# Cross-attention with tiles of 64 queries of two heads, fixed buffers for even and odd head pairs, and the output scaling on ScalarE

## The chip, the core and the metric

The kernel runs on one core of a Trainium2 chip. The metric is the device time of one execution in microseconds. The engines are TensorE (PE, its weight loads PEld), VectorE (DVE), ScalarE (ACT), GpSimd (POOL) and SyncE (SP), which issues the transfers.

## The reference

The kernel computes one layer: cross-attention of 16 x 100 = 1600 query rows over 16 x 1444 = 23104 context rows (all queries see all keys; 16 heads of width 16), then a mixture of 16 experts of which 2 are chosen, with a shared expert. Queries, keys, values and the softmax are rounded to 8 bits.

```python
q = fq_sym(heads((layernorm(x) @ Wq + bq) / 4), axis=-1)      # 16 heads x 1600 x 16
k = fq_sym(heads(ctx @ Wk + bk), axis=-1)                     # 16 heads x 23104 x 16
v = fq_sym(heads(ctx @ Wv + bv), axis=keys)
a = fq_unsigned(softmax(q @ k.T), axis=-1)                    # steps of max/255 in each row
x = x + merge(a @ v) @ Wp + bp
x = x + moe(layernorm(x))                                     # 16 experts, top 2, and a shared one
```

## The kernel before

The first stage projects and quantises queries, then the context in 46 blocks, and writes keys (as three bf16 parts, so 48 rows a head and 128 rows for a pair of heads), values and queries to DRAM. The last stage projects the attention's output and runs the experts. Between them lies the attention, which takes most of the time.

The attention goes over 8 pairs of heads and, inside a pair, over 13 tiles of 128 queries (13 x 128 = 1664 rows, of which 1600 are queries). A *round* is one tile; it has two *items*, one for each head of the pair (`hh`). So there are 8 x 13 x 2 = 208 items. One item holds 128 query rows and meets all 23104 keys, in 23 chunks (22 of 1024 keys and one of 576):

- PE computes the scores once for the row maxima (`maxima`, L666: 48 products of 482 or 480 keys an item, into three banks in turn) and once more for the exponentials (`scores`, L676: two halves of a chunk, into one of two double banks). The maxima run one item ahead.
- DVE reduces each of the 48 maxima products (`maximum`, L1075), then takes the maximum of the 48 (`item_max`, L1080) and makes scale and bias of the next item's exponentials (`bias_of`, L1085 and L1087).
- ACT computes the exponential of a chunk into bytes, with the row sum (L889).
- SP turns the bytes by transposing transfers (L407), and POOL widens them to bf16 (`widen`, L513) in four buffers.
- PE multiplies the turned bytes of a chunk by the values (`values`, L685: 8 products with 16 output columns), LP = 9 chunks behind the scores, into bank 7.
- DVE sums the row sums (L1093), inverts (L1097) and, at chunk LP of the next item, scales the finished 16 columns into `OA` (`heads_out`, L1103). PE's first `values` of the next item waits for that (`o_used`).

In every engine the order of the work is written out by hand: one round is unrolled, and the rounds run in loops (`all_rounds`: the first round, a loop over the other 12 tiles, then a loop over the pairs, L250, which holds one round and an inner loop over 12 tiles, L252). Because one body serves all pairs, the addresses of keys and queries (two copies of each in SBUF, for even and odd pairs) come from registers; `copy_of` refreshes two of them every fourth chunk. While one pair is worked on, SP loads the keys of the next pair (12 pieces), its queries, and its values into `VS` (6 pieces, in the first round), and POOL quantises the values block by block into `VN` (`scale_block`, `lift_block`, `round_block`; the first waits for all six pieces). At the start of a pair DVE copies `VN` to `VB` (`take_values`, L1111), and PE's first `values` of the pair waits for the copy (`vb_ok`).

Of the kernel before, what the change touches and what calls it, by code (L numbers as in the profile page):

```python
# [26 lines left out]
P = 128  # L27
# [42 lines left out]
def build(nc, x, ctx, Wq, bq, Wkv, bkv, Wp, bp, gate_w, w_gu, w_dn, s_gu, s_dn, out):  # L70
# [21 lines left out]
    K_STEP = NK // (NT - 1)  # L92
    K_WIDE = NK - (NT - 2) * K_STEP
    KQ_IN = 16 * (NT - 1) + 16
# [4 lines left out]
    assert D == 256 and NC % 2 == 1 and TAIL > BANK and KL % 2 == 0 and NB == 46 and WL <= P and NC > LP + LEAD + 2 and NT > 1  # L99
    VG = -(-NB // NT)  # L100
    VBLK = VG * NT
    NM = PAIRS * NT
# [7 lines left out]
    Qd = nc.dram_tensor("q_parts", [PAIRS, P, NT, 2 * P], BF16, kind="Internal").ap()  # L110

    with ExitStack() as es:
# [11 lines left out]
        VB = sb("VB", [P, VBLK * P], BF16)  # L124
        VN = sb("VN", [P, VBLK * P], BF16)
        VS = sb("VS", [P, max(VBLK * P, 4096)], F32)
        QP = sb("QP", [P, 2 * NT * 2 * P], BF16)
# [5 lines left out]
        NSQ = sb("NSQ", [P, NT * H], F32)  # L133
# [8 lines left out]
        VT = sb("VT", [P, VG * P], F32)  # L142
        svb = sb("svb", [P, D], F32)
        rvb = sb("rvb", [P, D], F32)
        PS = es.enter_context(nc.psum_tensor("PS", [P, 8 * BANK], F32))
# [40 lines left out]
        QAM, QRC = a0.take(H, F32, 4), a0.take(H, F32, 4)  # L186

# [37 lines left out]
        kq_in, vs_in, vs_zero, vq_ok, vb_ok = (sem(n) for n in ("kq_in", "vs_in", "vs_zero", "vq_ok", "vb_ok"))  # L225
# [15 lines left out]
        def next_round(m):  # L241

            return (m + 1) // NT % PAIRS, (m + 1) % NT
# [73 lines left out]
        def _(sp):  # L317
# [23 lines left out]
            with sp.Fori(0, NT) as t:  # L341
                sp.wait_ge(qtc_ok, t * 2 + 2)
                sp.dma_start(Qd[:, :, bass.ds(t, 1), :].rearrange("p r t n -> r p (t n)"),
                             QT.rearrange("r (p n) -> r p n", p=PAIRS)).then_inc(q_out, 16)

# [37 lines left out]
            def load_keys_piece(p, of, i):  # L383

                sp.dma_start(KT[:, bass.ds((p % 2) * NK + i * K_STEP, K_WIDE)],
                             Kd[bass.ds(of, 1), :, bass.ds(i * K_STEP, K_WIDE)].rearrange("a r n -> r (a n)")).then_inc(kq_in, 16)

            def load_queries(p, of):
                sp.dma_start(QP[:, bass.ds((p % 2) * (NT * 2 * P), NT * 2 * P)],
                             Qd[bass.ds(of, 1), :, :, :].rearrange("a r t n -> r (a t n)")).then_inc(kq_in, 16)  # L390
# [19 lines left out]
            def round_(p, t, start):  # L410
                m = p * NT + t
                for k in range(TURNS):
                    if isinstance(t, int) and t == 0:
                        if k == 2:
                            sp.wait_ge(vq_ok, p * (NT * VG) + NT * VG)
                            apart(sp)
                        if 0 <= k - 2 < V_PIECES:
                            load_values_piece((p + 1) % PAIRS, k - 2)
                        if k == 2 + V_PIECES:
                            sp.wait_ge(b_ok, p * (NT * POS) + 1)  # L420
                            apart(sp)
                            load_queries(p + 1, (p + 1) % PAIRS)
                    elif k == 1:
                        sp.wait_ge(kq_in, p * KQ_IN + (t * 16 + 32))
                        apart(sp)
                        load_keys_piece(p + 1, (p + 1) % PAIRS, t - 1)
                    turn_bytes(m, k)
# [10 lines left out]
            sp.wait_ge(vq_ok, (PAIRS + 1) * NT * VG)  # L438
            sp.wait_ge(kq_in, PAIRS * KQ_IN + 32)
# [3 lines left out]
            sp.dma_start(WPS.rearrange("p (c n) -> p c n", c=2), Wp.rearrange("(c p) n -> p c n", p=P)).then_inc(f_in, 16)  # L443
# [25 lines left out]
        def _(pool):  # L469
# [5 lines left out]
            g.then(pool.memset(QN, 0.0))  # L475
            g.then(pool.memset(KN[0], 0.0))
# [40 lines left out]
            def scale_block(p, t, j):  # L517

                n = (p * NT + t) * VG + j
                at = bass.ds(t * (VG * P) + j * P, P)  # L520
                tmp = VT[:, j * P:(j + 1) * P]
                if j == 0:
                    pool.wait_ge(vs_in, p * (16 * V_PIECES) + 32 * V_PIECES)
                    pool.wait_ge(vb_ok, p + 1)
                pool.wait_ge(vq_ok, n + (NT - 1) * VG + 1)
                apart(pool)
                pool.tensor_tensor(tmp.rearrange("w (j n) -> w j n", n=32), VS[:, at].rearrange("w (j n) -> w j n", n=32),  # L527
                                   rvb[:, bass.ds((p + 1) % PAIRS * 32, 32)].unsqueeze(1).to_broadcast([P, 4, 32]),
                                   ALU.mult).then_inc(vt_ok, 1)

            def lift_block(p, t, j):
                n = (p * NT + t) * VG + j
                tmp = VT[:, j * P:(j + 1) * P]
                pool.wait_ge(vt_ok, n * 2 + 1)
# [3 lines left out]
            def round_block(p, t, j):  # L538
                n = (p * NT + t) * VG + j
                pool.wait_ge(vt_ok, n * 2 + 2)  # L540
                apart(pool)
                pool.tensor_tensor(VN[:, bass.ds(t * (VG * P) + j * P, P)], VT[:, j * P:(j + 1) * P],
                                   magic[:, 0:1].to_broadcast([P, P]), ALU.subtract).then_inc(vq_ok, 1)

            def round_(p, t, start):
                m = p * NT + t
                for pos in range(POS):
                    widen(m, pos, start)
                    for j in range(VG):
                        at = LP * 2 + j * ((POS - LP * 2) // VG)  # L550
                        if pos == at:
                            scale_block(p, t, j)
                        if pos == at + 1:
                            lift_block(p, t, j)
                        if pos == at + 2:
                            round_block(p, t, j)
# [4 lines left out]
            pool.wait_ge(vq_ok, (PAIRS + 1) * NT * VG)  # L561
# [7 lines left out]
        def _(pe):  # L569
# [3 lines left out]
            def queries(t):  # L573
# [11 lines left out]
                for k in range(2):  # L585
                    for h in range(8):
                        last = nc.tensor.transpose(bank(6 + k).bitcast(BF16)[:, h * P:h * P + P],
# [66 lines left out]
            near_b, near_a = pe.alloc_register("keys_of_pass_b"), pe.alloc_register("keys_of_pass_a")  # L654

            def copy_of(register, value):

                pe.reg_mov(register, value)
                return pe.snap(register, min_val=0, max_val=NK)

            def maxima(item, kq, i):

                kb, qb = kq
# [3 lines left out]
                                 KT[:, bass.ds(kb + at, n)], start=True, stop=True).then_inc(a_ok, 1)  # L667

            def scores(g, kq, c, s, fresh):

                kb, qb = kq
                if not fresh or c >= 2:
                    pe.wait_ge(r_ok, g - 1)
                for half in range(2):
                    n = BANK if (c < NC - 1 or half == 0) else TAIL - BANK
# [568 lines left out]
```

## Time and profile before

| | |
|---|---|
| median of 3 runs | 7585.21 us (7584.61 to 7585.22) |
| profiled execution | 7585.2 us, its span 7583.4 us |
| first stage, to the first bias | 823.4 us |
| attention, first to last bias | 6026.5 us |
| rest | 733.5 us |

The span is the time from the first to the last instruction; the execution's own time lies 1.8 us above it. Busy time of an engine is the time in which it had an instruction running, register and branch instructions left out. "Idle before" is the time that an engine stood still ahead of an instruction, with what ended it; "issue" means that the profile shows nothing it waited for.

### The profile page before, as it was taken

Reading aid. Unit: us, or ns where it says so; the run is one execution under the profiler, and the core shown is the slowest. Engines: PE = TensorE matmul, PEld = TensorE weight load, DVE = VectorE, ACT = ScalarE, POOL = GpSimd, SP = SyncE. Lnnn points to the kernel's source line nnn. Section 1 sums busy time; section 2 is a strip of 40 time slices with the busy share of each in tenths; the row PEclk is TensorE's granted clock in tenths of the full one; section 3 lists DMA queues with packets and bytes.
Section 4 is the critical chain, followed back from the end, with each engine's and each line's share of the span. In section 5 each row is a group of like instructions: output and inputs, shape, how many; then the busy total and the mean of one; then the engine's idle time right before and its main releaser. Section 6 shows DMA issues by size and latency. Waiting matters only on the chain.

```text
span 7583.4 us, 240693 instructions
## 1 busy us (share of the span) xinstructions
PE 6767.9 (89%) x62198; PEld 3955.8 (52%) x63237; DVE 6634.6 (87%) x12777; ACT 6109.1 (81%) x10587; POOL 5586.4 (74%) x6186
## 2 busy tenths in 40 slices
PE   4897799999998999899989998999899989994999
PEld 2444355555555555555555555555555555552676
DVE  4888899999999999999999999999999999994211
ACT  1443599999999999899999998999899989993222
POOL 0443588988888898889888888888898889881000
PEclk9998899999999999999999999999999999995999
DMA  2555555575557555755575556555655565553000
GB/s 73 166 167 167 114 115 113 114 131 114 113 113 130 113 113 116 126 113 113 116 128 113 114 115 126 113 113 117 126 113 114 115 127 114 116 113 79 3 3 3
DMA packets 2678474, 835.41 MB, mean 110 GB/s; under 512 B 2533398, under 2 KB 2652742, under 8 KB 2678118
## 3 DMA queue, kind: packets, MB, share of 16 engines
q1 hardware_dynamic: 2678246, 832.67, 53.8%
q8 instruction: 106, 1.74, 0.1%
q14 instruction: 122, 1.00, 0.1%
HBM read 125.86 MB, written 79.43 MB: 27 GB/s over the span
## 4 chain that ended last, share of the span: by engine, by line
DVE 34%; issue 29%; PE 16%; ACT 8%; DVEq 2%; ACTq 0%; DMA 0%; POOL 0%; SPq 0%; POOLq 0%
DVE MX L1075 31%; ACT R L889 8%; PE PS L781 4%; PE PS L676 3%; PE PS L666 3%; PE PS L797 3%; PE PS L685 1%; PE PS L789 1%; DVEq L1074 1%; DVE OA L1103 1%; DVE sm L1097 0%; DVEq L1103 0%; DVE BS L1085 0%; DVE BS L1087 0%; PE PS L760 0%
## 5 line engine op out<-in xcount | busy, mean ns | idle before, releaser
L1075 DVE TENSOR_REDUCE MX<-PS 128x1 f32<-128x482 f32 (+1 forms) x10037 | 5781.8, 648 | 155.2 <-PE PS L666 55.6
L889 ACT ACTIVATE R<-PS,BS 128x1024 uint8<-128x1024 f32 (+1 forms) x4784 | 5606.9, 1202 | 376.0 <-PE PS L676 267.2
L513 POOL TENSOR_SCALAR RB<-X 128x1024 bf16<-128x1024 uint8 x4784 | 4929.7, 1047 | 780.8 <-PE PS L685 575.5
L666 PE MATMUL PS<-arena,QP 128*128 (+1 forms) x10037 | 3645.7, 370 | 202.9 <-DVE MX L1075 154.4
L676 PE MATMUL PS<-arena,QP 128*128 x8529 | 2624.1, 379 | 186.0 <-issue 165.2
L685 PEld LDWEIGHTS PS<-VB,RB 128*128 128x128 bf16 x38272 | 1643.3, 96 | 740.8 <-DVEq L1105 173.3
L685 PE MATMUL PS<-VB,RB 128*128 128x16 bf16 x38272 | 1665.9, 170 | 132.8 <-DVEq L1105 101.1
L676 PEld LDWEIGHTS PS<-arena,QP 128*128 (+1 forms) x9568 | 916.9, 96 | 1191.6 <-issue 890.6
L666 PEld LDWEIGHTS PS<-arena,QP 128*128 (+1 forms) x10037 | 961.5, 96 | 968.2 <-issue 431.0
L889 ACT ACTIVATION_READ_ACCUMULATOR R<-PS,BS 128x1 f32 x4784 | 1048.2, 219 | 0.0
L1206 DVE SCALAR_TENSOR_TENSOR VS<-PS,VS 128x176 f32<-128x176 f32 x234 | 93.8, 401 | 418.7 <-ACT VS L915 418.7
L488 POOL TENSOR_TENSOR arena<-arena 128x1024 f32<-128x1024 f32 x46 | 98.1, 2132 | 470.8 <-DVE arena L1030 470.8
L857 ACT ACTIVATE arena<-PS 128x512 bf16<-128x512 bf16 (+1 forms) x368 | 197.9, 587 | 289.8 <-PE PS L625 289.3
L915 ACT ACTIVATE VS<-PS 128x176 f32<-128x176 f32 x234 | 74.2, 317 | 388.9 <-PE PS L781 388.9
L615 PE MATMUL PS<-arena 128*128 128x512 f32 x736 | 332.8, 606 | 2.3 <-DVEq L1011 2.3
L781 PE MATMUL PS<-arena,VS 128*128 (+1 forms) x936 | 317.2, 463 | 12.0 <-DVE VS L1218 10.6
L797 PE MATMUL PS<-arena,VS 88*128 (+1 forms) x936 | 238.6, 379 | 0.0
L615 PEld LDWEIGHTS PS<-arena 128*128 128x128 f32 x736 | 140.9, 197 | 163.0 <-issue 156.8
L781 PEld LDWEIGHTS PS<-arena,VS 128*128 128x128 f32 x936 | 176.7, 191 | 80.8 <-issue 18.5
L625 PE MATMUL PS<-identb,arena 128*128 128x128 bf16 x1472 | 140.8, 226 | 62.5 <-ACT arena L857 39.1
L527 POOL TENSOR_TENSOR VT<-VS,rvb 128x128 f32 (+1 forms) x416 | 190.1, 457 | 0.0
L797 PEld LDWEIGHTS PS<-arena,VS 88*128 88x128 f32 x936 | 159.6, 190 | 13.7
(114 smaller groups left out, 2116.2 us busy)
## 6 DMA issues: line engine op xcount, KB each, us to landing
arena<-k_parts SPq DMA_DIRECT2D x96, 482.2 KB, 3.7
k_parts<-arena SPq DMA_DIRECT2D x45, 1024.0 KB, 6.4
X<-R SPq DMA_TRANSPOSE x2392, 3.1
VS<-v_values SPq DMA_DIRECT2D x45, 576.0 KB, 6.2
arena<-in_ctx SPq DMA_DIRECT2D x45, 512.0 KB, 7.0
v_values<-arena SPq DMA_DIRECT2D x45, 512.0 KB, 3.3
QP<-q_parts SPq DMA_DIRECT2D x9, 832.0 KB, 5.4
q_parts<-VS SPq DMA_DIRECT2D x13, 512.0 KB, 3.2
```

The lines of the kernel that those rows point to most:

```text
L513: pool.tensor_scalar(RB[h][:, :].rearrange("w (b j q) -> w b j q", b=4, j=2), TT[s][:, at:at + CH // 2].bitcast(U8).rearrange("w (b q j) - ...
L527: pool.tensor_tensor(tmp.rearrange("w (j n) -> w j n", n=32), VS[:, at].rearrange("w (j n) -> w j n", n=32), rvb[:, bass.ds((p + 1) % PAIR ...
L615: last = nc.tensor.matmul(bank(KV_BANKS[j]), CT[s][:, n * P:n * P + P], WKV[:, c * 2 * D:(c + 1) * 2 * D], start=c == 0, stop=c == 1)
L625: last = nc.tensor.transpose(bank(4 + p % 2).bitcast(BF16)[:, j * P:j * P + P], KN[s][:, (j * PAIRS + p) * P:(j * PAIRS + p + 1) * P], ide ...
L666: nc.tensor.matmul(bank(4 + i % 3)[:, 0:n], QP[:, bass.ds(qb, P)], KT[:, bass.ds(kb + at, n)], start=True, stop=True).then_inc(a_ok, 1)
L676: last = nc.tensor.matmul(bank(2 * s + half)[:, 0:n], QP[:, bass.ds(qb, P)], KT[:, bass.ds(kb + (c * CH + half * BANK), n)], start=True, s ...
L685: last = nc.tensor.matmul(bank(7)[:, 0:HD], RB[s][:, n * P:n * P + P], VB[:, at:at + HD], start=c == 0 and n == 0, stop=c == NC - 1 and n ...
L781: last = nc.tensor.matmul(bank(s)[:, 0:I2], FT[:, c * P:c * P + P], WG[:, bass.ds(e * (2 * I2) + c * I2, I2)], start=c == 0, stop=c == 1)
L797: last = nc.tensor.matmul(bank(4)[:, 0:D], HS[s][0:HALF, c * P:c * P + P], WD[0:HALF, bass.ds(e * (2 * D) + c * D, D)], start=es_ == 0 and ...
L857: nc.scalar.activation(KO[s].rearrange("r (p b w j) -> r p b w j", p=PAIRS, b=2, j=2)[:, p, 0:pairs, 0:w, :], bank(4 + p % 2).bitcast(BF16 ...
L889: nc.scalar.activation(R[k % RING][:, at:at + w], bank(2 * s, 2)[:, 0:w], ACT.Exp, bias=BS[:, hh, 0:1], scale=BS[:, hh, 1:2], accum_out=ZC ...
L1075: nc.vector.tensor_reduce(MX[:, par * DA + d:par * DA + d + 1], ap, axis=A_AXIS, op=ALU.max).then_inc(a_used, 1)
```

## The change

A tile becomes 64 queries, but of both heads of the pair: rows 0 to 63 are head 0, rows 64 to 127 head 1. One item is such a tile, so there are 8 x 25 = 200 items. A round holds two consecutive items (tiles), and two pairs share 25 rounds; one of these rounds spans the end of the even and the start of the odd pair. `two_pairs` writes out that sequence: a round, a loop, two rounds, a loop, a round; `place` gives pair, side and tile of an item. Keys, queries and now also the values have a fixed place for even pairs (side 0) and for odd pairs (side 1), so key and value addresses are constants; `VN` and `take_values` go. POOL writes the next pair's values straight into the other side, two blocks in each item.

`values` multiplies by both heads' values at once (32 columns; head 0's rows use the first 16, head 1's rows the last 16). `heads_out` moves from DVE to ACT, as two copies of 64 rows with a scale, just before the exponential of chunk LP; DVE tells it by `iz_ok` that the inverse is there. `bias_of` signals by its own instructions instead of waiting for the second one. The query scales reach their new layout through DRAM (`Sd`, three small transfers), and the projection `Wp` is loaded in 16 pieces instead of one.

```diff
+    VG = 2
+    VBLK = VG * T
+    NM = PAIRS * T // 2
         def all_rounds(eng, round_):
-            round_(0, 0, True)
-            with eng.Fori(1, NT) as t:
-                round_(0, t, False)
-            with eng.Fori(1, PAIRS) as p:
-                round_(p, 0, False)
-                with eng.Fori(1, NT) as t:
-                    round_(p, t, False)
+            def two_pairs(s, start):
+                round_(s, 0, 0, start)
+                with eng.Fori(1, MID - 1) as b:
+                    round_(s, b, 0, False)
+                round_(s, MID - 1, 0, False)
+                round_(s, MID, 0, False)
+                with eng.Fori(MID + 1, T - 1) as b:
+                    round_(s, b, 1, False)
+                round_(s, T - 1, 1, False)
+            two_pairs(0, True)
+            with eng.Fori(1, PAIRS // 2) as s:
+                two_pairs(s, False)
...
             # SP, in a round that starts a pair (u: the item of the round)
+                        at = -(-u * NC // TURN) + 2
+                        if 0 <= k - at < V_PIECES:
+                            load_values_piece((pair + 1) % PAIRS, k - at)
...
-            sp.dma_start(WPS.rearrange("p (c n) -> p c n", c=2), Wp.rearrange("(c p) n -> p c n", p=P)).then_inc(f_in, 16)
+            for pair in range(PAIRS):
+                for hh in range(2):
+                    sp.dma_start(WPS[pair * HD:(pair + 1) * HD, hh * D:(hh + 1) * D],
+                                 Wp[(pair * 2 + hh) * HD:(pair * 2 + hh + 1) * HD, :]).then_inc(f_in, 16)
...
             # POOL
                 for pos in range(POS):
                     widen(m, pos, start)
+                    u, c = pos // NC, pos % NC
+                    pair, sd, tile = place(s, b, side, u)
                     for j in range(VG):
-                        at = LP * 2 + j * ((POS - LP * 2) // VG)
+                        at = LP + 1 + j * 5
+                        if c == at:
+                            scale_block(m * 2 + u, pair, sd, tile, j)
...
             # PE
+            def values(g, slot, side, c):
                 pe.wait_ge(rb_ok, g + 1)
                 for n in range(8):
-                    at = (c * 8 + n) * 32 + hh * HD
-                    last = nc.tensor.matmul(bank(7)[:, 0:HD], RB[s][:, n * P:n * P + P], VB[:, at:at + HD],
+                    at = side * (VBLK * P) + (c * 8 + n) * 32
+                    last = nc.tensor.matmul(bank(7)[:, 0:32], RB[slot][:, n * P:n * P + P], VB[:, at:at + 32],
...
             # ACT
+            def heads_out(item, pair, tile):
+                act.wait_ge(iz_ok, item + 1)
+                apart(act)
+                act.wait_ge(pv_ok, item * NC + NC)
+                apart(act)
+                oa = OA[:, :, :].rearrange("q t n -> q (t n)")
                 for hh in range(2):
+                    rows = slice(hh * Q64, (hh + 1) * Q64)
+                    nc.scalar.activation(oa[rows, bass.ds(tile * (PAIRS * HD) + pair * HD, HD)],
+                                         bank(7)[rows, hh * HD:(hh + 1) * HD], ACT.Copy, scale=sm[rows, 4:5]).then_inc(o_used, 1)
...
+                        if c == LP and (not start or u > 0):
+                            heads_out(m * 2 + (u - 1), last_pair, last_tile)
...
             # DVE
-                nc.vector.tensor_scalar_mul(BS[:, hh, 1:2], nsq, -1.0)
+                nc.vector.tensor_scalar_mul(BS[:, u, 1:2], nsq, -1.0).then_inc(bias_ok, 1)
                 v.settle()
-                v.then(nc.vector.tensor_scalar(BS[:, hh, 0:1], sm[:, 2:3], nsq, LN255, ALU.mult, ALU.add))
-                dve.sem_inc(bias_ok, 1)
+                nc.vector.tensor_scalar(BS[:, u, 0:1], sm[:, 2:3], nsq, LN255, ALU.mult, ALU.add).then_inc(bias_ok, 1)
+            def inverse_ok():
+                v.settle()
+                dve.sem_inc(iz_ok, 1)
-            def heads_out(item, p, t, hh):
-                v.settle()
-                dve.wait_ge(pv_ok, item * NC + NC)
-                v.then(nc.vector.tensor_scalar_mul(OA[:, bass.ds(t, 1), bass.ds(p * 32 + hh * HD, HD)].rearrange("q a n -> q (a n)"),
-                                                   bank(7)[:, 0:HD], sm[:, 4:5]))
-                dve.sem_inc(o_used, 1)
-            def take_values(p):
-                dve.wait_ge(vq_ok, p * (NT * VG) + NT * VG)
-                apart(dve)
-                nc.vector.tensor_copy(VB[:, :], VN[:, :]).then_inc(vb_ok, 1)
```

## Rows read from the trace of the kernel before

**Rows 1.** Windows: length, busy us of PE, PEld, DVE, ACT, POOL in 23 items.

```profile
1637.70:2295.60 657.90, 612.68 (x6279) 354.75 (x6394) 645.76 (x1244) 624.09 (x1059) 587.20 (x665) 1.00 0.59 115
```

**Rows 2.** The bias instruction, once an item: whole run, then 1611 to 2297 us.

```profile
L1087 DVE TENSOR_SCALAR BS<-sm,NSQ x209: 202/204/213, 823.4 to 6849.9; 128x1 f32<-128x1 f32 x105
...
L1087 DVE TENSOR_SCALAR BS<-sm,NSQ x24: 202/204/206, 1637.7 to 2295.6; 128x1 f32<-128x1 f32 x24
```

**Rows 3.** Waits in the 23 items: us in total, times, longest us.

```profile
ACT R L889 <- PE PS L676: 25.4, 23, 1.4
PEld PS L685 <- DVEq L1105: 19.7, 23, 1.0
```

**Rows 4.** Timeline of DVE, chunk LP of one item, then the item's end.

```profile
3501.01 1.77 DVE L1075 TENSOR_REDUCE MX<-PS 128x1 f32<-128x480 f32 x3
3502.70 0.23 DVE L1103 TENSOR_SCALAR OA<-PS,sm 128x16 f32 x1
3503.16 14.24 DVE L1075 TENSOR_REDUCE MX<-PS 128x1 f32<-128x480 f32 x25 [0.23 <-DVE OA L1103]
...
3518.18 0.21 DVE L1087 TENSOR_SCALAR BS<-sm,NSQ 128x1 f32<-128x1 f32 x1
3518.61 10.28 DVE L1075 TENSOR_REDUCE MX<-PS 128x1 f32<-128x482 f32 x18 [0.22 <-DVE BS L1087]
```

**Rows 5.** Timeline of ACT, chunk LP of the item before, of this item, its end.

```profile
3472.62 1.23 ACT L889 ACTIVATE R<-PS,BS 128x1024 uint8<-128x1024 f32 x1
...
3501.59 1.23 ACT L889 ACTIVATE R<-PS,BS 128x1024 uint8<-128x1024 f32 x1
...
3502.77 1.24 ACT L889 ACTIVATE R<-PS,BS 128x1024 uint8<-128x1024 f32 x1
...
3520.35 1.20 ACT L889 ACTIVATE R<-PS,BS 128x1024 uint8<-128x1024 f32 x1 [0.87 <-PE PS L676]
```

**Rows 6.** Timeline of PE, the same chunks LP of both items.

```profile
3474.32 0.36 PE L685 MATMUL PS<-VB,RB 128*128 128x16 bf16 x8 [0.62 <-DVEq L1105]
...
3503.04 0.36 PE L685 MATMUL PS<-VB,RB 128*128 128x16 bf16 x8 [0.37 <-DVEq L1105]
3503.26 0.59 PE L666 MATMUL PS<-arena,QP 128*128 x2
```

**Rows 7.** Timeline of ACT in the last stage: small copies and an exponential.

```profile
6868.71 0.20 ACT L897 ACTIVATE VS<-PS 128x32 f32<-128x32 f32 x1 [17.53 <-PE PS L749]
...
6954.22 0.38 ACT L905 ACTIVATE VS<-PS 128x256 f32<-128x256 f32 x1 [2.93 <-PE PS L767]
6954.50 0.38 ACT L906 ACTIVATE OA<-PS 128x256 f32 x1
6956.20 0.31 ACT L909 ACTIVATE VS<-VS,sm 128x16 f32<-128x16 f32 x1 [1.32 <-DVEq L1188]
```

**Rows 8.** A pair's start: waits, the copies' waiters, ACT, the values' transfers.

```profile
PE PS L676 <- issue: 5.7, 3, 5.3
...
  PE PS L685: 23.1, 7
...
2332.02 1.20 ACT L889 ACTIVATE R<-PS,BS 128x1024 uint8<-128x1024 f32 x1 [6.64 <-PE PS L676]
...
2354.61 0.49 SPq L399 DMA_DIRECT2D VS<-v_values  x1
...
VS<-v_values SPq DMA_DIRECT2D x1, 8.0 KB, 4.9
```

**Rows 9.** Groups by line: table loads of the last stage, the products with the values.

```profile
L905 ACT ACT_TABLE_LOAD x13 | 16.7, 1283 | 0.2
...
L685 PE MATMUL PS<-VB,RB 128*128 128x16 bf16 x38272 | 1665.9, 170 | 132.8 <-DVEq L1105 101.1
```

**Rows 10.** Behind the attention: the transfers that the projection waits for.

```profile
6860.78 0.53 SPq L445 DMA_DIRECT2D VS<-in_L_ffn_gate_w  x1
...
6868.29 0.28 PEld L749 LDWEIGHTS PS<-identf,VS 16*128 16x128 f32 x2 [10.26 <-DMA VS<-in_L_ffn_gate_w]
```

More of the change, by code:

```diff
@@ L515, in widen, with scale_block @@
                                    1.0, 0.0, ALU.mult, ALU.add).then_inc(rb_ok, 1)
-            def scale_block(p, t, j):
-                n = (p * NT + t) * VG + j
-                at = bass.ds(t * (VG * P) + j * P, P)
+            def scale_block(item, pair, side, tile, j):
+                n = item * VG + j
+                if isinstance(tile, int) and tile == 0 and j == 0:
+                    pool.wait_ge(vs_in, pair * (16 * V_PIECES) + 32 * V_PIECES)
+                    apart(pool)
                 tmp = VT[:, j * P:(j + 1) * P]
[L522 to L525, printed above, removed]
+                pool.wait_ge(vq_ok, n + (VBLK - VG + 1))
@@ L651, in _, with maxima @@
                 turn_keys(b, b % 2)
[L654 to L663, printed above, removed]
+            def maxima(item, side, qb, i):
                 at, n = a_span(i)
@@ L666, in maxima, with scores @@
                 nc.tensor.matmul(bank(4 + i % 3)[:, 0:n], QP[:, bass.ds(qb, P)],
[L667 to L671 removed]
+                                 KT[:, side * NK + at:side * NK + at + n], start=True, stop=True).then_inc(a_ok, 1)
+            def scores(g, side, qb, c, s, fresh):
                 if not fresh or c >= 2:
@@ new lines, in round_ @@
+            def round_(s, b, side, start):
+                m = s * T + b
+                spots = [place(s, b, side, k) for k in range(4)]
+                sides = [sd for _, sd, _ in spots]
+                qbs = [snap((tile + sd * T) * P) for _, sd, tile in spots]
+                side_before = place(s, b, side, -1)[1]
+                for u in range(2):
+                    g0 = snap(m * POS + u * NC)
+                    item = m * 2 + u
+                    fresh = start and u == 0
+                    pair, _, tile = spots[u]
+                    for c in range(NC):
+                        g, pos = g0 + c, u * NC + c
+                        k = u + (1 if c < NC - LEAD else 2)
+                        if c == NC - LEAD and isinstance(spots[k][2], int) and spots[k][2] == 0:
+                            pe.wait_ge(kq_in, s * sum(KQ_IN) + (KQ_IN[0] if sides[k] == 1 else sum(KQ_IN)) + 32)
+                            apart(pe)
+                        scores(g, sides[u], qbs[u], c, pos % 2, fresh)
@@ L718, in round_ @@
                         for i in A_SLOTS[2 * c]:
-                            maxima(item + ahead, (keys_a, qa), i)
+                            maxima(m * 2 + k, sides[k], qbs[k], i)
                         if c >= LP:
-                            if c == LP and first and hh == 0:
-                                pe.wait_ge(vb_ok, p + 1)
+                            if c == LP and isinstance(tile, int) and tile == 0:
+                                pe.wait_ge(vq_ok, pair * VBLK + VBLK)
                                 apart(pe)
@@ L729, in round_ @@
                         for i in A_SLOTS[2 * c + 1]:
-                            maxima(item + ahead, (keys_a, qa), i)
+                            maxima(m * 2 + k, sides[k], qbs[k], i)
             pe.wait_ge(vm_ok, 1)
@@ L888, in round_ @@
                         act.wait_ge(b_ok, m * POS + pos + 1)
-                        nc.scalar.activation(R[k % RING][:, at:at + w], bank(2 * s, 2)[:, 0:w], ACT.Exp, bias=BS[:, hh, 0:1],
-                                             scale=BS[:, hh, 1:2],
-                                             accum_out=ZC[:, hh * NC + c:hh * NC + c + 1]).then_inc(r_ok, 1)
+                        nc.scalar.activation(R[k % RING][:, at:at + w], bank(2 * slot, 2)[:, 0:w], ACT.Exp, bias=BS[:, u, 0:1],
+                                             scale=BS[:, u, 1:2],
+                                             accum_out=ZC[:, u * NC + c:u * NC + c + 1]).then_inc(r_ok, 1)
             all_rounds(act, round_)
+            heads_out(2 * NM - 1, PAIRS - 1, T - 1)
             act.wait_ge(ft_ok, 1)
```

275 lines of the change are left out of this document (140 added, 135 removed).

## The prediction, on record before the change was built

> **What bounds the kernel now.** I read the windows first, then the period of an item, then the timeline of one item engine by engine, and last the two ends of the attention. The attention holds 6026.5 of the span's 7583.4 us [rows 2], and in a stretch of 657.9 us in it four engines are nearly full [rows 1]. So the price of an item is what matters, and no engine can take on work unseen.
>
> The bias instruction runs once an item. Over 23 items inside a pair it takes 2295.6 - 1637.7 = 657.9 us, 28.60 us an item. From first to last bias lie 6026.5 us for 208 items, of which 208 x 28.60 = 5949.7; the other 76.8 are lost at the 8 starts of pairs, 9.6 each [rows 2].
>
> In the 23 items DVE was busy for 28.08 us an item, ACT 27.13, PE 26.64, POOL 25.53 [rows 1]. DVE's 0.5 of idle is its waits for its own small instructions [rows 4]. The reader is to see two things in the timeline. DVE takes a maxima product every (14.24 - 0.65) / 24 = 0.566 us, 27.2 us for 48; the rest of its period is small instructions, of which `heads_out` is (3503.16 - 3501.01) - 3 x 0.566 = 0.45 and the bias 3518.61 - 3518.18 = 0.43 up to the next reduction [rows 4]. And ACT, which takes a chunk every 1.18 us [rows 5], stands still twice an item: for scores at the item's start, 25.4 / 23 = 1.10 us [rows 3], because PE was held by DVE's late reductions, and for a short time at chunk LP, because PE's `values` waited for `heads_out` (19.7 / 23 = 0.86 us on the weight loads [rows 3]).
>
> So one loop sets the pace: ACT's chunks 0 to 8, release of bank 7, PE's next maxima, DVE's reductions to the item's end with the bias among them, PE's scores, ACT again. DVE alone would need nearly as long, but ACT has its place in that loop.
>
> **The change part by part.**
>
> *Fewer items.* 208 become 200, with the same 48 reductions and 23 chunks in each: 8 x 28.60 = -228.8 us if the pace stays.
>
> *`heads_out` leaves DVE.* This frees 0.45 us of DVE in each item. The bias no longer waits for its second instruction: reductions of 0.65 us start every 0.566, so neighbours overlap by 0.08, and the next reduction can start 0.21 - 0.08 = 0.13 after that instruction instead of 0.43, a gain of 0.30 (bounds: the idle of 0.22, and 0.43 less nothing). DVE alone would then need 28.60 - 0.45 - 0.30 = 27.85. The new signal for the inverse has its instruction done two reductions earlier and costs DVE nothing; if it were late, it would hold ACT.
>
> *`heads_out` comes to ACT, ahead of chunk LP's exponential.* Behind it are queued that exponential, then PE's `values` of the new item with all its maxima and scores, then DVE's reductions. Today PE gets bank 7 back 3503.04 - 3501.59 = 1.45 us after ACT began chunk LP - 1, and 3474.32 - 3472.62 = 1.70 in the item before; mean 1.58 [rows 5, 6]. After the change ACT is free at 1.18. No row shows such a copy. A copy of 32 columns without a scale pointer took 0.20, an exponential of 16 with a pointer 0.31, and two copies started 0.28 apart [rows 7]. PE answered 3503.04 - 3502.93 = 0.11 after DVE's end [rows 4, 6]. Lower bound: copies of 0.20, pitch 0.10, release at 1.18 + 0.10 + 0.20 + 0.11 = 1.59. Upper bound: 0.31 each without overlap, and two more waits and address registers exposed, which I put at the bias's 0.43: 1.18 + 0.43 + 0.62 + 0.11 = 2.34. I take 2.05 (pitch 0.28, copy 0.31, and 0.17 for the waits): the nearest row is the pair of copies with a register address. PE gets the bank 0.47 later than now (0.01 to 0.76).
>
> The Trainium skill, in "ScalarE: Activation LUTs", section "What ACT_TABLE_LOAD costs", states 186 ns + 0.833 ns a column, 93 ns for a pointer, and 93 ns of overlap back to back. The rows of 0.20 and 0.31 agree. By the page's overlap the pitch would be an estimated 0.2 instead of 0.28, and the sum about 15 us lower. Its "Rules for kernel authors" want multiplications on VectorE, which speaks against this edit: DVE needed one instruction of 0.22 [rows 4], ACT will need two of 0.3.
>
> *The loop in sum.* +0.47 for the release, -0.30 for the bias. Two smaller terms: the first reduction behind the release waits for its product (0.63: 0.22 to the product, 0.37 in it, 0.04) where now it waits for DVE (0.70), -0.07; and PE no longer copies key addresses into registers at chunk 0, where it is late, for which I put -0.1 (0 to -0.2). Together 0.00, so the pace stays at 28.6 (27.85, where DVE alone is the floor, to 29.1, with the latest release and the smallest gains). The 0.45 that DVE saves turns into its waiting at chunk LP.
>
> *32 output columns.* Eight products of 16 columns take 0.36 us [rows 6], one of them 0.17 [rows 9], so they start (0.36 - 0.17) / 7 = 0.027 apart, though 482 columns take only 0.59 - 0.37 = 0.22 [rows 6]; a fixed pitch, which I expect to hold at 32: nothing. If the columns were added in full, 16 more at 0.22 / 482 each are 0.007 us, 184 times 1.3 us an item; PE has 28.60 - 26.64 = 2.0 idle [rows 1], so it would still be hidden.
>
> *Starts of pairs.* `take_values` goes: PE waited 23.1 / 7 = 3.3 us for it each time. PE also stood 5.3 us for no visible cause where the loop over pairs jumps back [rows 8]; that jump is taken 6 times now and twice afterwards. New is a wait: POOL scales the first block behind chunk 10 of a pair's first item instead of behind its 18th, and it needs all six value pieces. The last of these landed at 2354.61 + 4.9 = 2359.5, 27.5 us after the pair's first exponential [rows 8]; without the copy's 3.3 us, and with the first piece a little earlier, about 25.5. POOL then has 0.46 + 1.05 of work before chunk 11 is widened, at 27.0; PE wants it at its chunk 20, near 20 x 1.18 + 1.2 = 24.8. So PE stalls about 2.3 us, some 1.2 more in odd pairs, whose pieces start a chunk later: 3 on average (0 to 6). Sum: 2 x 5.3 + 8 x 3 + 8 for start-up = 42.6 against 76.8: -34 (-58 to -5).
>
> *The ends.* 16 pieces of `Wp` instead of one add 15 issues of about 0.58 us ahead of what the projection waits for [rows 10]; the wait now ends 7.5 after the last issue, behind the large `x` transfers, so part is covered: +5 (+3 to +9). The first stage loses the copy at its end and gains three small transfers behind its queries: -2 (-4 to +4).
>
> Against the execution's 7585.2 us (span plus 1.8; the median is the same): -228.8 - 34 + 0 + 3 = -260, so 7325 us.
>
> **The rivals.** *DVE alone sets the pace.* If the copies cost next to nothing in the loop, the period falls to 27.85: 200 x 0.75 = 150 us less, 7175. For it speaks that DVE is busy 98% of the item; against it that ACT and PE stand in the same loop and get a later release.
>
> *ACT's copies are dearer.* With the release at the upper bound and the waits not hidden behind the exponential, 0.5 us more an item, 100 us: 7425. For it: ACT starts the next chunk 1.18 us after the last and has no room in between.
>
> *The copies force table loads: slower.* A load takes 1.28 us; 13 of them stand in a loop of the last stage that copies and exponentiates, at its head [rows 9]. A copy between two exponentials could need one on either side: 2 x 1.28 x 200 = 513, so 7838. One load an item, 256 us, already eats the gain of 260: that is the point from which it decides. Against it: in that loop itself the copies at 6954 stand directly ahead of an exponential, with no load between [rows 7]; the loop is entered from a square root, the attention's loops from exponentials. A sentence of the Trainium skill's same page, section "Table sets", says that copy is in every set.
>
> *The new width costs in proportion.* If 32 columns took 0.054 us instead of 0.027, PE would need 5.0 us more an item against 2.0 idle: 3.0 x 200 = 600, so 7925. A pitch of 0.027 is four times what the columns of a wide product would make of 16, so it is a fixed one; the Trainium skill, "TensorE: Matmul & The Clock Gate", section "Wait — 56ns, not 53.3ns?", gives about 25 ns as the floor and measured it with 32 columns.
>
> That the change doesn't do what it says can't be: 1600 / 64 = 25 tiles without a remainder.
>
> **How the numbers follow.** Chances: the forecast 0.71, DVE alone 0.14, dearer copies 0.10, table loads 0.03, proportional width 0.02. The likeliest case is 7325; its own range, from the bounds of the release, the pair starts and the ends taken together, is 7260 to 7400. To hold 8 in 10 the range goes a little into both neighbours: 7205 to 7410. Faster by over 0.2% (15 us, about what this kernel's measurement can tell): 0.95, the first three cases less a little; within 0.2%: 0.01; slower: 0.04.
>
> **What the profile afterwards would show.** 9600 reductions of the main loop instead of 9984, 4600 exponentials instead of 4784. The bias's period about 28.6; if it is 27.9, DVE is still the floor. Two ACT copies at chunk LP, starting 0.2 to 0.3 apart, with no table load beside them; PE's `values` waiting for ACT instead of DVE, and about 0.7 us of DVE idle behind it. The 32-column products still 0.025 to 0.03 apart. No copy of `VB`; at a pair's start POOL waiting for the values' transfer for some 5 us, and PE for POOL for about 3. Two stalls of 5 us on PE instead of six. PE's first product behind the attention waiting for the 16 `Wp` pieces. The forecast is wrong if the period isn't within 28.2 to 29.0, above all if ACT's copies sit in the loop with another length than 0.9 us together.

## The result, and the profile after

The changed kernel took 7251.22 us (median of 4 executions, 7242.58 to 7254.25) against 7584.91 (7582.78 to 7585.22) of the kernel before on the same chip: a ratio of 0.9559, 95% interval 0.9542 to 0.9575. The forecast was 7325, its range 7205 to 7410. The gain was 334 us where 260 were forecast. Measured again beside the experiments, the kernel before took 7583.11 and 7585.06, so all times are compared directly below.

Groups of the profile by line, after the change (count | busy us, mean ns | idle before, releaser):

```profile
L1122 DVE TENSOR_REDUCE MX<-PS 128x1 f32<-128x482 f32 (+1 forms) x9653 | 5549.8, 650 | 124.0 <-PE PS L699 123.6
L928 ACT ACTIVATE R<-PS,BS 128x1024 uint8<-128x1024 f32 (+1 forms) x4600 | 5394.3, 1200 | 156.1 <-PE PS L709 150.6
...
L718 PE MATMUL PS<-VB,RB 128*128 128x32 bf16 x36800 | 1635.6, 177 | 198.0 <-ACT OA L910 162.1
...
L566 POOL TENSOR_TENSOR VT<-VS,rvb 128x128 f32 (+1 forms) x400 | 183.2, 458 | 22.2 <-DMA VS<-v_values 22.2
```

The lines have moved: the exponentials are now L928, the scores L709, `values` L718, the maxima L699, the reductions L1122, the bias L1134, and ACT's copies L910. DVE, which inside a pair stood still only for its own small instructions before, now waits for PE's maxima, 123.6 us in the whole run. The products of 32 columns take 177 ns in the mean, 7 more than those of 16 (170 in [rows 9]).

The bias instruction after the change, in the whole run and in a stretch inside the second pair (duration ns min/median/max, first and last start us):

```profile
L1134 DVE TENSOR_SCALAR BS<-sm,NSQ x201: 202/204/214, 818.8 to 6513.8; 128x1 f32<-128x1 f32 x101
...
L1134 DVE TENSOR_SCALAR BS<-sm,NSQ x20: 202/204/206, 1648.8 to 2184.8; 128x1 f32<-128x1 f32 x20
```

Against [rows 2] this divides the gain. In the stretch an item takes 536.0 / 19 = 28.21 us (the items alternate between 28.03 and 28.41, mean 28.22) against 28.60. The longer ones are those at whose start PE jumps back in one of the two short loops: PE's queue has the branch there (the row below), and the weight load for the item's first scores stands 0.48 us with nothing else to wait for. Behind the last pass of a loop two short items follow each other (the bias starts at 2156.79, 2184.82 and 2212.86).

```profile
L259 PEldq COMPARE_BRANCH  x1: 207/207/207, 1677.7 to 1677.7; - x1
```

From first to last bias lie 5695.0 us, of which 200 x 28.22 = 5644 are the items' price and 51 the starts of pairs, against 5949.7 and 76.8. The first bias comes 4.6 us earlier; behind the last one 734.8 of the span's 7248.6 us remain, against 733.5. So the span lost 334.8 us: 229 by 8 items fewer, 76 by 0.38 us less an item, 26 at the starts of pairs, 3 at the ends.

A window of 560 us in that stretch (length, busy us of PE, PEld, DVE, ACT, POOL, then the granted clock as a share, the share of the DMA engines and GB/s), and the waits in it (us in total, times, longest us):

```profile
1650.00:2210.00 560.00, 534.80 (x5524) 287.48 (x5523) 551.84 (x1052) 548.71 (x954) 508.93 (x575) 1.00 0.60 116
```

```profile
PEld PS L709 <- ACT R L928: 55.1, 228, 0.3
...
PEld PS L718 <- ACT OA L910: 24.1, 20, 1.3
...
ACT R L928 <- PE PS L709: 10.3, 20, 0.8
DVE MX L1122 <- PE PS L699: 7.5, 20, 0.6
...
PEld PS L709 <- issue: 4.4, 9, 0.5
```

ACT's wait for scores at an item's start has fallen from 1.10 us [rows 3] to 10.3 / 20 = 0.52. DVE is busy 98.5%; of its 8.2 us of idle, 7.5 are its wait for the first product behind the release of bank 7. Chunk LP of one item on ACT, PE and DVE, and then the item's end on DVE (timeline: start, us, engine, line):

```profile
1688.30 1.23 ACT L928 ACTIVATE R<-PS,BS 128x1024 uint8<-128x1024 f32 x1
...
1689.48 0.57 ACT L910 ACTIVATE OA<-PS,sm 64x16 f32 x2
1690.09 1.20 ACT L928 ACTIVATE R<-PS,BS 128x1024 uint8<-128x1024 f32 x1
```

```profile
1690.11 0.36 PE L718 MATMUL PS<-VB,RB 128*128 128x32 bf16 x8 [0.81 <-ACT OA L910]
1690.33 0.57 PE L699 MATMUL PS<-arena,QP 128*128 128x482 bf16 x2
```

```profile
1687.82 2.33 DVE L1122 TENSOR_REDUCE MX<-PS 128x1 f32<-128x480 f32 x4
1690.73 13.68 DVE L1122 TENSOR_REDUCE MX<-PS 128x1 f32<-128x482 f32 x24 [0.58 <-PE PS L699]
...
1705.19 0.20 DVE L1134 TENSOR_SCALAR BS<-sm,NSQ 128x1 f32<-128x1 f32 x1
1705.31 10.27 DVE L1122 TENSOR_REDUCE MX<-PS 128x1 f32<-128x482 f32 x18
```

The copies start 1.18 us after chunk LP - 1, as an exponential would have; no table load and no gap stands ahead of them. Both take 0.57 together (0.27 each, so 0.30 apart). PE has the bank 1690.11 - 1688.30 = 1.81 us after chunk LP - 1 began, and the first reduction follows 0.62 later. At the item's end the next reduction starts 0.12 after the bias began, where it took 0.43 before [rows 4].

### The profile page after: what moved, and what is told of

Its sections match the earlier page's. It is cut to its first block, busy times and chain, and to the rows that moved or that the text cites. A ratio compares the mean times of both kernels' runs of the same rounds, so it can differ in the third digit from the quotient of the medians.

```text
span 7248.6 us, 213057 instructions
## 1 busy us (share of the span) xinstructions
PE 6603.5 (91%) x61013; PEld 3635.5 (50%) x61013; DVE 6335.7 (87%) x12133; ACT 5992.7 (83%) x10619; POOL 5379.6 (74%) x5955
## 4 chain that ended last, share of the span: by engine, by line
ACT 34%; PE 22%; issue 18%; DVE 9%; ACTq 2%; SPq 1%; DMA 1%; POOL 1%; DVEq 0%; POOLq 0%
ACT R L928 33%; DVE MX L1122 8%; PE PS L709 6%; PE PS L699 6%; PE PS L805 4%; PE PS L821 3%; PE PS L718 2%; ACT OA L910 1%; ACTq L927 1%; SPq L438 1%; PE PS L813 1%; POOL RB L553 0%; DMA VS<-v_values 0%; ACTq L910 0%; PE PS L784 0%
## 5 line engine op out<-in xcount | busy, mean ns | idle before, releaser
L1122 DVE TENSOR_REDUCE MX<-PS 128x1 f32<-128x482 f32 (+1 forms) x9653 | 5549.8, 650 | 124.0 <-PE PS L699 123.6
L928 ACT ACTIVATE R<-PS,BS 128x1024 uint8<-128x1024 f32 (+1 forms) x4600 | 5394.3, 1200 | 156.1 <-PE PS L709 150.6
L553 POOL TENSOR_SCALAR RB<-X 128x1024 bf16<-128x1024 uint8 x4600 | 4741.7, 1045 | 631.6 <-PE PS L718 380.5
L699 PE MATMUL PS<-arena,QP 128*128 128x482 bf16 (+1 forms) x9653 | 3509.7, 371 | 120.1 <-DVE MX L1122 97.9
L709 PE MATMUL PS<-arena,QP 128*128 128x512 bf16 x9200 | 2736.9, 379 | 26.1 <-ACT R L928 17.7
L718 PEld LDWEIGHTS PS<-VB,RB 128*128 128x128 bf16 x36800 | 1579.6, 96 | 1052.3 <-ACT OA L910 240.8
L718 PE MATMUL PS<-VB,RB 128*128 128x32 bf16 x36800 | 1635.6, 177 | 198.0 <-ACT OA L910 162.1
L699 PEld LDWEIGHTS PS<-arena,QP 128*128 (+1 forms) x9653 | 915.5, 96 | 1038.4 <-DVE MX L1122 647.5
L709 PEld LDWEIGHTS PS<-arena,QP 128*128 (+1 forms) x9200 | 664.7, 97 | 787.4 <-ACT R L928 553.2
L928 ACT ACTIVATION_READ_ACCUMULATOR R<-PS,BS 128x1 f32 x4600 | 996.9, 217 | 0.0
L566 POOL TENSOR_TENSOR VT<-VS,rvb 128x128 f32 (+1 forms) x400 | 183.2, 458 | 22.2 <-DMA VS<-v_values 22.2
```

The costliest lines, as they stand in the source:

```text
L553: pool.tensor_scalar(RB[h][:, :].rearrange("w (b j q) -> w b j q", b=4, j=2), TT[s][:, at:at + CH // 2].bitcast(U8).rearrange("w (b q j) - ...
L699: nc.tensor.matmul(bank(4 + i % 3)[:, 0:n], QP[:, bass.ds(qb, P)], KT[:, side * NK + at:side * NK + at + n], start=True, stop=True).then_i ...
L709: last = nc.tensor.matmul(bank(2 * s + half)[:, 0:n], QP[:, bass.ds(qb, P)], KT[:, at:at + n], start=True, stop=True)
L718: last = nc.tensor.matmul(bank(7)[:, 0:32], RB[slot][:, n * P:n * P + P], VB[:, at:at + 32], start=c == 0 and n == 0, stop=c == NC - 1 and ...
L928: nc.scalar.activation(R[k % RING][:, at:at + w], bank(2 * slot, 2)[:, 0:w], ACT.Exp, bias=BS[:, u, 0:1], scale=BS[:, u, 1:2], accum_out=Z ...
L1122: nc.vector.tensor_reduce(MX[:, par * DA + d:par * DA + d + 1], ap, axis=A_AXIS, op=ALU.max).then_inc(a_used, 1)
```

## The experiments

The theory is that one loop through ACT, PE and DVE sets the pace, as the prediction says, that each of its pieces (bias, PE's addresses, release of bank 7) counts in full in every item, and that DVE alone is a floor a little below. The rivals stand with each run. "..." marks code that is left out.

**The bias, undone and done alone.** The first kernel is the changed one with the wait for the bias's second instruction back:

```diff
-  nc.vector.tensor_scalar(BS[:, u, 0:1], ...).then_inc(bias_ok, 1)
+  v.then(nc.vector.tensor_scalar(BS[:, u, 0:1], ...))
+  dve.sem_inc(bias_ok, 1)
...
```

> The changed kernel, with DVE's old wait for the second bias instruction put back. Loop theory (ACT's chunks 0 to 8, release of bank 7, DVE's reductions and bias, PE's scores): the bias lies in the loop, so the item's period goes from 28.22 to 28.5 us and the time up by 200 x 0.30 = 60, to 7311 us. Rival, that ACT alone sets the pace now: DVE has idle time to absorb it, under 10 us.

Measured: 7301.38 us (7297.69 to 7305.02), ratio 0.963 (0.9614 to 0.9646), 50 slower than the change where 60 were expected. Period and waits:

```profile
L1134 DVE TENSOR_SCALAR BS<-sm,NSQ x20: 203/204/205, 1654.9 to 2196.9; 128x1 f32<-128x1 f32 x20
```

```profile
ACT R L928 <- PE PS L709: 16.5, 20, 1.1
...
DVE MX L1122 <- PE PS L699: 7.5, 19, 0.6
DVE MX L1122 <- DVE BS L1134: 4.4, 20, 0.2
```

The period is 542.0 / 19 = 28.53, 0.31 more. DVE's own wait of 0.22 an item comes back, ACT's wait for scores grows by 6.2 / 20 = 0.31, and DVE's wait for the first product at chunk LP doesn't shrink: nothing in the loop makes the delay up. Of the 200 x 0.31 = 62 us, 13 come back at the starts of pairs: (6562.3 - 818.8) - 200 x 28.53 = 38 us are lost there, not 51.

The second kernel is the one before, with this part of the change alone:

```diff
...
-  nc.vector.tensor_scalar_mul(BS[:, hh, 1:2], nsq, -1.0)
+  nc.vector.tensor_scalar_mul(BS[:, hh, 1:2], nsq, -1.0).then_inc(bias_ok, 1)
...
-  v.then(nc.vector.tensor_scalar(BS[:, hh, 0:1], ...))
+  nc.vector.tensor_scalar(BS[:, hh, 0:1], ...).then_inc(bias_ok, 1)
-  dve.sem_inc(bias_ok, 1)
...
```

> The kernel before with the bias part of the change alone (the bias's instructions signal by themselves, and the next reduction doesn't wait for the second). Loop theory: 0.30 us less in each of 208 items, -62 us: 7523. Rival: in the kernel before, DVE's idle is made up elsewhere in the item, and the time stays at 7585.

Measured: 7515.96 us (7512.62 to 7517.87), ratio 0.9911 (0.9896 to 0.9926), 69 faster than before where 62 were expected.

```profile
L1087 DVE TENSOR_SCALAR BS<-sm,NSQ x20: 202/204/206, 1657.6 to 2195.1; 128x1 f32<-128x1 f32 x20
```

537.5 / 19 = 28.29 us an item, 0.31 less than before (208 x 0.31 = 64 us). It is the same 0.31 in either kernel: the bias sits in the loop of both.

**Key addresses.** The changed kernel with the keys' addresses again in registers, refreshed every fourth chunk:

```diff
...
+  if c % 4 == 0:
+      keys_b = copy_of(near_b, sides[u] * NK)
+  if c % 4 == 0 or c == NC - LEAD:
+      keys_a = copy_of(near_a, sides[k] * NK) if sides[k] != sides[u] else keys_b
...
-  KT[:, side * NK + at:side * NK + at + n]
+  KT[:, bass.ds(keys + at, n)]
```

> The changed kernel, with the key addresses again in two registers that are refreshed every fourth chunk. Loop theory: PE's way from DVE's last reduction to the scores of the item's start gets longer by what it became shorter, 0.18 and 0.30 us in the two items of a round: 200 x 0.24 = 48 us more, 7299. Rival, that PE's register work is hidden in its idle time and the quicker start of an item has another cause: within 10 us of 7251.

Measured: 7298.98 us (7298.55 to 7300.9), ratio 0.9627 (0.9611 to 0.9643), 48 slower than the change. Bias and waits (scores are L716 here):

```profile
L1145 DVE TENSOR_SCALAR BS<-sm,NSQ x20: 202/204/206, 1657.8 to 2199.0; 128x1 f32<-128x1 f32 x20
```

```profile
PEld PS L716 <- issue: 86.0, 329, 0.8
...
ACT R L939 <- PE PS L716: 14.9, 20, 1.0
```

541.2 / 19 = 28.48 us an item, 0.26 more. PE's weight loads for the scores stand 86.0 us ("issue": nothing that the profile shows was waited for; the edit put register instructions there) where the change has 4.4. The 86.0 is not what the edit costs: in the change the same loads stand 55.1 us for ACT to free their banks, a wait that this kernel does not have. But at an item's start ACT waits for just these scores, 4.6 / 20 = 0.23 longer, and that is nearly the 0.26.

**One copy in place of two.** The changed kernel with one copy of 128 rows; it leaves out the second head's outputs (its rows get the first head's columns):

```diff
-  for hh in range(2):
-      rows = slice(hh * Q64, (hh + 1) * Q64)
+  for hh in range(1):
+      rows = slice(0, P)
...
-      ... scale=sm[rows, 4:5]).then_inc(o_used, 1)
+      ... scale=sm[rows, 4:5]).then_inc(o_used, 2)
```

> The changed kernel with one ACT copy of 128 rows in place of the two of 64 rows; it leaves out the outputs of each pair's second head (its rows get the first head's columns). Loop theory: the release of bank 7 comes one pitch, 0.31 us, earlier, and the period falls by as much, down to the floor that DVE alone sets (28.0, against 28.22): 0.22 x 200 = 44 us, so about 7207; without the floor 62 us, 7190. Rival: the copies are hidden in the loop, and the time stays at 7251.

Measured: 7189.17 us (7183.49 to 7189.61), ratio 0.9479 (0.9465 to 0.9494), 62 faster than the change. ACT and PE at chunk LP, bias, and DVE's wait:

```profile
1704.67 1.23 ACT L928 ACTIVATE R<-PS,BS 128x1024 uint8<-128x1024 f32 x1
...
1705.85 0.30 ACT L910 ACTIVATE OA<-PS,sm 128x16 f32 x1
1706.01 1.24 ACT L928 ACTIVATE R<-PS,BS 128x1024 uint8<-128x1024 f32 x1
```

```profile
1706.21 0.36 PE L718 MATMUL PS<-VB,RB 128*128 128x32 bf16 x8 [0.54 <-ACT OA L910]
```

```profile
L1134 DVE TENSOR_SCALAR BS<-sm,NSQ x20: 203/204/205, 1665.4 to 2196.4; 128x1 f32<-128x1 f32 x20
```

```profile
DVE MX L1122 <- PE PS L699: 2.9, 9, 0.4
```

The bank is back after 1.54 us instead of 1.81, 0.27 earlier, and the period falls to 531.0 / 19 = 27.95, by the same 0.27: 54 of the 62 us, the rest at the starts of pairs. The release is in the loop with its full length. The floor that the expectation put at 28.0 wasn't there: DVE still waits 2.9 / 20 = 0.15 an item, so it alone would need 27.8. It waits in 9 of the 20 items, those at whose start PE jumps back; the others (27.76) DVE fills without a wait.

**The outputs' scaling back on DVE.** The changed kernel with the two operations of 64 rows on DVE, and without the wait that the kernel before had behind its one:

```diff
-  nc.scalar.activation(oa[rows, ...], bank(7)[rows, ...], ACT.Copy, scale=sm[rows, 4:5])
...
+  nc.vector.tensor_scalar_mul(oa[rows, ...], bank(7)[rows, ...], sm[rows, 4:5])
...
```

> The changed kernel with the output scaling back on DVE, as two instructions of 64 rows. Loop theory: DVE alone needs 28.0 + two instructions and their waits (0.23 x 2 + about 0.2) = 28.6 to 28.7 an item, and the release of bank 7 waits for DVE's reduction under way: period 28.5 to 28.8, 7307 to 7370. Rival: ACT's copies set the pace, and taking them away frees 0.6 us an item: 7251 - 120 = 7131.

Measured: 7271.40 us (7269.56 to 7273.71), ratio 0.9588 (0.9573 to 0.9603), only 20 slower than the change. Timeline of DVE at chunk LP:

```profile
1860.66 1.77 DVE L1119 TENSOR_REDUCE MX<-PS 128x1 f32<-128x480 f32 x3
1862.35 0.49 DVE L1146 TENSOR_SCALAR OA<-PS,sm 64x16 f32 x2
1862.87 7.53 DVE L1119 TENSOR_REDUCE MX<-PS 128x1 f32<-128x480 f32 x13
```

and the bias in the second and the third pair:

```profile
L1131 DVE TENSOR_SCALAR BS<-sm,NSQ x20: 203/204/206, 1650.7 to 2190.5; 128x1 f32<-128x1 f32 x20
```

```profile
L1131 DVE TENSOR_SCALAR BS<-sm,NSQ x21: 203/204/206, 2362.8 to 2929.7; 128x1 f32<-128x1 f32 x21
```

539.8 / 19 = 28.41 us an item in the second pair, for a reason that stays open, and 566.9 / 20 = 28.35 in the third, as in all others. The direction is the theory's, the size isn't: it lies under the range expected. The two operations cost DVE 1862.87 - 1860.66 - 3 x 0.566 = 0.51 us, not 0.66, and they stand on a floor of 27.8 (above), not 28.0: 28.3. So with this DVE sets the pace (it waits for no other engine, and outside the second pair the items no longer alternate), and with ACT's copies the loop does; the two places differ by 0.13 us an item, 26 us, of which the starts of pairs take back 8 ((6531.6 - 818.1) - 200 x 28.35 = 43 lost there, not 51). The move to ACT, taken by itself, is worth less than the bias (50) or the addresses (48). The rival (without copies ACT would run away) is out.

**Maxima ahead of the values.** A new order on PE in the changed kernel, at chunk LP alone: the maxima of the chunk come before the `values` that wait for bank 7.

```diff
+  for i in A_SLOTS[2 * c + 1]:
+      maxima(m * 2 + k, sides[k], qbs[k], i)
...
-  for i in A_SLOTS[2 * c + 1]:
+  for i in A_SLOTS[2 * c + 1] if c != LP or fresh else []:
```

> The changed kernel, with PE's two maxima products of chunk LP put ahead of its wait for the release of bank 7. Loop theory: DVE no longer idles behind the release (about 0.7 us an item), the loop falls below DVE's own 27.85 and DVE sets the pace: period 27.85 to 27.95, 54 to 74 us less, 7177 to 7197. Rival, that ACT with its copies sets the pace: within 10 us of 7251.

Measured: 7198.36 us (7197.17 to 7199.75), ratio 0.9494 (0.9478 to 0.951), 53 faster than the change; the expectation ended at 7197. The same window, the bias in the whole run, and DVE in two neighbouring items:

```profile
1650.00:2210.00 560.00, 534.41 (x5466) 283.46 (x5566) 559.32 (x1062) 551.19 (x961) 511.56 (x581) 1.00 0.60 117
```

```profile
L1136 DVE TENSOR_SCALAR BS<-sm,NSQ x201: 202/203/212, 817.7 to 6460.1; 128x1 f32<-128x1 f32 x101
```

```profile
1640.61 0.20 DVE L1136 TENSOR_SCALAR BS<-sm,NSQ 128x1 f32<-128x1 f32 x1
...
1651.63 16.00 DVE L1124 TENSOR_REDUCE MX<-PS 128x1 f32<-128x480 f32 x28
...
1668.42 0.20 DVE L1136 TENSOR_SCALAR BS<-sm,NSQ 128x1 f32<-128x1 f32 x1
...
1679.45 16.37 DVE L1124 TENSOR_REDUCE MX<-PS 128x1 f32<-128x480 f32 x28
...
1696.61 0.20 DVE L1136 TENSOR_SCALAR BS<-sm,NSQ 128x1 f32<-128x1 f32 x1
```

The wait for the first product is gone, and DVE is busy 559.32 of 560.00 us. But DVE alone does not set the pace. The items take 27.81 and 28.19 in turn, mean 28.00: the short ones are at DVE's floor of 27.8, and in the long ones, at whose start PE jumps back, the same 28 reductions take 0.37 longer. In 560 us, 83 of 960 reductions start 0.61 us behind the last instead of 0.566, and each of the 83 starts 0.04 us after the end that the trace gives for its own product on PE, as here:

```profile
1687.07 0.37 PE L699 MATMUL PS<-arena,QP 128*128 128x482 bf16 x1
```

```profile
1687.47 0.66 DVE L1124 TENSOR_REDUCE MX<-PS 128x1 f32<-128x482 f32 x1
```

So DVE waits for PE there, and PE for ACT: before most pairs of scores its weight loads stand for the release of a bank (4.6 us in the long item, 18 times), and the late reductions come two to 1.19 us, ACT's pace of a chunk. The busy share hides this wait, because reductions of 0.65 us overlap and a start 0.04 late leaves no idle time.

**Starts of pairs.** The changed kernel with the value blocks scaled behind chunks 16 and 19 instead of 10 and 15:

```diff
-  at = LP + 1 + j * 5
+  at = 16 + j * 3
```

> The changed kernel, with POOL's two value blocks of an item behind chunks 16 and 19 instead of 10 and 15. If the stall at a pair's start is POOL's wait for the six value pieces, it goes: 8 x 3 to 4 us less, 7219 to 7227, and the period of 28.22 inside a pair stays. Rival, that the transposing transfers are held up by the pieces anyway: no change.

Measured: 7230.29 us (7229.55 to 7232.13), ratio 0.9535 (0.9519 to 0.9551), 21 faster than the change. The waits at the start of a pair, first in the changed kernel, then in this one (2955 to 2990 and 2950 to 2990 us):

```profile
POOL RB L553 <- DMA X<-R: 4.6, 4, 2.3
PE PS L718 <- POOL RB L553: 4.5, 2, 4.0
POOL VT L566 <- DMA VS<-v_values: 3.8, 1, 3.8
```

```profile
POOL RB L553 <- DMA X<-R: 5.2, 6, 1.8
PE PS L718 <- POOL RB L553: 3.0, 6, 1.1
```

The wait for the value pieces is gone in all 8 places; the wait of PE that remains comes from the turning transfers, which POOL waits for (5.2 us) and which the edit doesn't touch. That they are late because of the value pieces beside them is likely, but no run shows it. From first to last bias lie 5676.6 us at an unchanged period, so 33 us are lost at the starts instead of 51.

**Both together.**

> The two edits that gained something, together: PE's maxima ahead of its values at chunk LP, and the scaling of the value blocks later in the first item. If the first made DVE alone the bound of the loop and the second takes time from the starts of pairs only, they add up: 7198 - 21 = 7177 us, with the bias's period still 28.0. Rival: with DVE full, the time at the start of a pair is made up or lost by DVE too, so that the second edit gives little: 7190 to 7198.

Measured: 7189.66 us (7187.82 to 7191.02), ratio 0.948 (0.9467 to 0.9493): 62 faster than the change and the fastest of all that compute everything. It falls at the rival's end of the expectation (7190 to 7198 against 7177); the edits don't add up.

```profile
L1136 DVE TENSOR_SCALAR BS<-sm,NSQ x201: 201/204/213, 818.6 to 6451.4; 128x1 f32<-128x1 f32 x101
```

From first to last bias the kernel with the maxima first loses (6460.1 - 817.7) - 200 x 28.00 = 42 us at starts, this one (6451.4 - 818.6) - 200 x 28.02 = 29: 13 instead of 21, since the kernel with the maxima first already loses 9 less there than the change, and 0.02 an item, 4 us, goes the other way.

## Why the prediction was right, and where its sum was off

*Fewer items: right.* The page counts 9653 reductions for 10037 before, 8 x 48 fewer, and 4600 exponentials; 8 x 28.60 = 229 us. That is arithmetic on counts and was not tried by itself.

*The bias: right, shown from both sides.* Forecast -0.30, measured +0.31 when undone and -0.31 when done alone.

*The release of bank 7: the term that was mis-sized most.* The step "I take 2.05 (pitch 0.28, copy 0.31, and 0.17 for the waits)" gave +0.47; measured 1.18 + 0.30 + 0.27 + 0.06 = 1.81, +0.23 against the mean of 1.58. The 0.17 for two waits and the registers is zero: the copies start 1.18 behind the exponential ahead of them, as another exponential would, so the waits lie under it. The copy takes 0.27, PE answers in 0.06 instead of 0.11, and only the pitch came out higher, 0.30 for 0.28. By the Trainium skill, "ScalarE: Activation LUTs", section "What ACT_TABLE_LOAD costs", a copy of 16 columns with a pointer would be an estimated 0.29, near the 0.27 measured; its overlap would have made the pitch an estimated 0.2, and there the measurement decides.

*PE's registers: mis-sized.* Forecast -0.10 (0 to -0.20), for which the prediction gave no row; the undone edit costs 0.26, and from the loop's pieces 0.24 remain: outside the bound. The trace of before showed the waits as "issue" ahead of the scores' weight loads, without saying which of them fall on an item's start.

*The loop in sum.* +0.23 - 0.07 - 0.24 - 0.30 = -0.38 an item where 0.00 was forecast: 76 us, nearly all by which the forecast missed. The -0.24 here is what remains; with the 0.26 and 0.31 of the runs the sum is -0.41. The claim that DVE's 0.45 turns into waiting at chunk LP was right in kind: DVE waits there in every item, 7.5 / 20 = 0.38 instead of 0.7, because the release is earlier.

*What was luck.* 7251 lies outside the likeliest case's own range (7260 to 7400); it is inside the stated one because that had been widened towards the rivals. It stands midway between the forecast (74 us above) and the rival "DVE alone" (76 below), and the period of 28.22 midway between 28.6 and 27.85, at the very edge of the 28.2 to 29.0 that was to bear the forecast out. The other sign failed: the copies with their waits take 1.81 - 1.18 = 0.63 us, not 0.9. So time and period don't tell the two cases apart. DVE's wait at chunk LP and the runs with the bias and the single copy do, and they speak for the loop. The two mis-sized terms erred to the same side, the slow one.

*Starts of pairs: right in kind.* PE's stall for POOL, and POOL's for the values' transfer, are there (22.2 us for 8 starts on POOL, 2.8 each where some 5 were forecast). Forecast 42.6 us for all starts, measured 51, of 76.8 before. That the turning transfers are late as well was missed. The prediction's step to "about 25.5" doesn't follow from its own terms (27.5 - 3.3 = 24.2); measured, the block starts 25.7 to 28.6 us behind the pair's first exponential, so that PE's stall came out near the forecast by luck (2.0 to 4.0 us at the seven later starts). Two jump-backs on PE remain, as said; the first in a timeline of PE, and the branch of the long loop on PE's queue (two jumps, and one pass through at the end):

```profile
3661.77 0.38 PE L699 MATMUL PS<-arena,QP 128*128 128x482 bf16 x1 [0.18 <-DVE MX L1122]
3666.33 1.03 PE L709 MATMUL PS<-arena,QP 128*128 128x512 bf16 x2 [4.18 <-issue]
```

```profile
L264 PEldq COMPARE_BRANCH  x3: 83/4283/4290, 3661.9 to 6514.7; - x3
```

*The ends.* Forecast +3, measured -3. PE's wait behind the attention is 12.3 us instead of 10.26 [rows 10], so the 16 pieces of `Wp` cost 2, not 5; the first stage gained 4.6, not 2.

*The rivals.* DVE alone (7175) was the nearest wrong one: its floor of 27.85 was right (27.8 by the run with one copy), but the loop held the change 0.4 above it, and even with the release shortened or the maxima ahead of it only the items without PE's jump reach it. Dearer copies: no, cheaper. Table loads: none beside the copies (the exponentials' line has one in the whole run). Width in proportion: no; eight products take 0.36, one 0.177, so they start (0.36 - 0.177) / 7 = 0.026 apart, as with 16 columns. That agrees with about 25 ns in the Trainium skill, "TensorE: Matmul & The Clock Gate", section "Wait — 56ns, not 53.3ns?". The Trainium skill, "ScalarE: Activation LUTs", section "Rules for kernel authors", advises to keep multiplications on VectorE. That cost 20 us here (7271 against 7251), where VectorE has no time left.

## What to carry to other kernels

When four engines are over 90% busy, look for the loop that passes through them: here a delay of 0.3 us in it cost 0.3 us in every item on each of the three engines where it was tried, and two waits under an exponential cost nothing. Then the cheapest gains are in the order of the work: here PE's products that need nothing were queued behind one that waits, and moving them ahead (7198 us) gave more than moving the scaling to another engine (7251 against 7271). A short wait that stands behind an exponential of 1.2 us on the same engine should be priced at nothing, and register work of an engine's queue by the point where it falls, not by its average. And a busy share of 99.9% is no proof that an engine sets the pace: look at the spacing of its instructions.

## What the hardware showed that was not expected

- Two copies of 64 rows and 16 columns put off the exponential behind them by 0.61 us (1689.48 to 1690.09), one of 128 rows by 0.16 (1705.85 to 1706.01). Behind the single copy, which takes 0.30, the exponential starts before the copy's end; within and behind the pair nothing overlaps.
- The jump back over a long loop body holds PE's queue for 4.28 us (5.3 us of standing at the one in [rows 8]). The jump of the short loops takes 0.21 there, but the item that holds it takes 0.38 longer than its neighbour (28.41 for 28.03); for 76 such jumps that is an estimated 29 us.
- Addresses in registers cost 0.26 us an item. The waits in the profile don't say so: 86.0 us of "issue" in 560 us of one kernel stand against 4.4 us of "issue" and 55.1 us for ACT in the other.
- With DVE 99.9% busy, one reduction in twelve starts 0.04 us late because its product has only just ended.
